# Mixture-of-experts layer in blocks of 64 slots on two column halves, three weight buffers for three queues of blocks

## What was changed

The slots are grouped into blocks of 64, and the array is worked as two column halves: in the gate and up products half 0 computes one half of the hidden units and half 1 the other, for the same 64 slots; in the down product the halves compute the two halves of the output columns. Blocks in expert order are cut into three queues of equal length, and steps take one block from each queue in turn; each queue has a weight buffer of its own (three instead of two), reloaded when the queue comes to another expert. The loop runs in iterations of six steps. Token rows are still gathered 128 at a time (two blocks), into one buffer instead of two; the result buffer is one instead of two, half as wide. The routing computes the queue order and the list of loads. The results are gathered back after the last store, all 28 in buffers of their own, and VectorE alone weighs and adds them. In the fence removed lines are mostly left out; they are in the listing above.

```diff
+G = 2
+BS = P // G
+LB = BS.bit_length() - 1
+NQ_W = 3
+FH, DH = FI // G, D // G
+N1 = 2 * FH
+MAX_BLOCKS = (T * TOPK + E * (BS - 1)) // BS
+MIN_BLOCKS = -(-T * TOPK // BS)
+RMAX = -(-MAX_BLOCKS // NQ_W)
+IT = G * NQ_W
+TPI = IT // G
+MAX_IT = -(-NQ_W * RMAX // IT)
...
+FILL = -(-(MAX_TILES - MIN_TILES) // HG)
+N_LOADS = E + NQ_W - 1
...
+        W2 = pm.put("W2", [P, NQ_W, W2_N])
+        assert w_base + 4 * W2_N <= w_free
+        bias3 = pm.put("bias3", [P, NQ_W, N1])
+        hs = pm.put("hs", [P, D])
+        hT2 = [pm.put(f"hT2{i}", [P, KC, P]) for i in range(TPI)]
+        gu = pm.put("gu", [P, N1])
+        act = pm.put("act", [P, FH])
+        actT = pm.put("actT", [P, FH // P, P])
+        ysb = pm.put("ysb", [P, DH])
         Gk = pm.put("Gk", [P, TOPK, MT])
         slot_i = pm.put("slot_i", [P, TOPK * MT], I32)
...
+        py = Plan(nc, w_base, w_base + 12 * W2_N)
+        yg = [[py.put(f"yg{m}{k}", [P, D]) for k in range(TOPK)] for m in range(MT)]
 
...
+            link(dve, ts(cnt_i[:, :], cnt[:, :], float(BS - 1), None, ALU.add))
+            link(dve, ts(nb_i[:, :], cnt_i[:, :], LB, None, ALU.arith_shift_right))
+            link(dve, ts(nt[:, :], nb_i[:, :], 1.0, None, ALU.max))
             for k in range(TOPK):
...
...
             sl = slot[:, :, :].rearrange("p k m -> p (k m)")
             link(dve, vt.tensor_copy(slot_i[:, :], sl))
+            link(dve, ts(srow_i[:, :], slot_i[:, :], LB, None, ALU.arith_shift_right))
+            dve.wait_ge(sem("m_fet"), 1)
+            ts(first_e[0:1, :], PS[0:1, 0, 0:NQ_W], float(E - 1), None, ALU.min).then_inc(sem("m_first"), 1)
+            link(dve, vt.tensor_copy(blk_f[:, :], srow_i[:, :]))
+            ts(que_f[:, :], blk_f[:, :], rounds[:, :], None, ALU.is_ge)
+            link(dve, stt(row_f[:, :], blk_f[:, :], -float(BS), sl, ALU.mult, ALU.add))
+            link(dve, stt(que_f[:, :], blk_f[:, :], rounds2[:, :], que_f[:, :], ALU.is_ge, ALU.add))
+            link(dve, ts(que_f[:, :], que_f[:, :], wrap[:, :], None, ALU.mult))
+            link(dve, stt(blk_f[:, :], blk_f[:, :], float(NQ_W), que_f[:, :], ALU.mult, ALU.add))
+            link(dve, stt(sl, blk_f[:, :], float(BS), row_f[:, :], ALU.mult, ALU.add))
+            link(dve, vt.tensor_copy(slot_i[:, :], sl))
             link(dve, ts(srow_i[:, :], slot_i[:, :], P - 1, None, ALU.bitwise_and))
...
             dve.wait_ge(sem("m_tet"), 1)
...
+            def load_gate_up(e, q):
+                sp.dma_start(W2[:, q, 0:W2_D], A["W2"][e, :, 0:W2_D]).then_inc(sem("m_wg"), 16)
+
+            def load_bias(e, q):
+                for g in range(G):
+                    sp.dma_start(bias3[g * BS:(g + 1) * BS, q, :],
+                                 A["b2"][e, g:g + 1, :].to_broadcast([BS, N1])).then_inc(sem("m_wg"), 16)
+
+            def load_down(e, q):
+                sp.dma_start(W2[:, q, W2_D:W2_N], A["W2"][e, :, W2_D:W2_N]).then_inc(sem("m_wd"), 16)
...
+            sp.wait_ge(sem("m_first"), 1)
+            sp.wait_ge(sem("moe_st0"), 16 * ((MT + 1) // 2))
+            sp.wait_ge(sem("moe_st1"), 16 * (MT // 2))
+            for q in range(1, NQ_W):
+                if q == 2:
+                    sp.wait_ge(sem("m_tab"), 1)
+                e = sp.value_load(first_e[0:1, q:q + 1], min_val=0, max_val=E - 1)
+                sp.wait_ge(sem("m_wg"), GU_INC * q)
+                load_gate_up(e, q)
+                load_bias(e, q)
+                if q == 2:
+                    sp.wait_ge(sem("m_gk"), TOPK)
+                sp.wait_ge(sem("m_wd"), DN_INC * q)
+                load_down(e, q)
+            with sp.Fori(NQ_W, N_LOADS) as i:
+                e = sp.value_load(load_i[0:1, 0, bass.ds(i, 1)], min_val=0, max_val=E - 1)
+                q = sp.value_load(load_i[0:1, 1, bass.ds(i, 1)], min_val=0, max_val=NQ_W - 1)
+                done = sp.value_load(load_i[0:1, 2, bass.ds(i, 1)], min_val=1, max_val=MAX_STEPS)
+                sp.wait_ge(sem("m_wg"), GU_INC * i)
+                sp.wait_ge(sem("m_gu"), done)
+                sp.dma_start(W2[:, bass.ds(q, 1), 0:W2_D].rearrange("p a n -> p (a n)"), A["W2"][e, :, 0:W2_D]).then_inc(sem("m_wg"), 16)
+                sp.wait_ge(sem("m_act"), done)
+                for g in range(G):
+                    sp.dma_start(bias3[g * BS:(g + 1) * BS, bass.ds(q, 1), :].rearrange("p a n -> p (a n)"),
+                                 A["b2"][e, g:g + 1, :].to_broadcast([BS, N1])).then_inc(sem("m_wg"), 16)
+                sp.wait_ge(sem("m_wd"), DN_INC * i)
+                sp.wait_ge(sem("m_y"), done)
+                sp.dma_start(W2[:, bass.ds(q, 1), W2_D:W2_N].rearrange("p a n -> p (a n)"),
+                             A["W2"][e, :, W2_D:W2_N]).then_inc(sem("m_wd"), 16)
+        def iterations(eng, one):
             eng.wait_ge(sem("m_tab"), 1)
...
+            def gather(t, k):
+                if not (isinstance(t, int) and t == 0):
+                    pool.wait_ge(sem("m_tp"), 2 * t)
+                nc.gpsimd.tensor_copy(idxc[k][:, :], idx[:, bass.ds(t, 1)]).then_inc(sem("m_ic"), 1)
+                pool.wait_ge(sem("m_ic"), t + 1)
                 pool.sem_inc(sem("m_go"), 1)
...
+            pool.wait_ge(sem("m_idx"), 1)
+            pool.wait_ge(sem("moe_st0"), 16 * ((MT + 1) // 2))
+            pool.wait_ge(sem("moe_st1"), 16 * (MT // 2))
+            gather(0, 0)
+            pool.wait_ge(sem("m_tab"), 1)
+            n_it = pool.value_load(np_i[0:1, 1:2], min_val=MIN_IT, max_val=MAX_IT)
+            ahead(0)
+            with pool.Fori(1, MAX_IT) as it:
+                with pool.If(it < n_it):
+                    ahead(it)
+            last = pool.value_load(np_i[0:1, 2:3], min_val=MIN_IT * IT - 1, max_val=MAX_STEPS - 1)
+            pool.wait_ge(sem("m_yo"), 16 * G * last + 16 * G)
+            for m in range(MT):
+                for k in range(TOPK):
+                    c = k * MT + m
+                    nc.gpsimd.indirect_dma_start(out=yg[m][k][:, :], out_offset=None, in_=y_d[:, :],
+                                                 in_offset=bass.IndirectOffsetOnAxis(ap=slot_i[:, c:c + 1].bitcast(U32), axis=0)).then_inc(sem(f"m_cg{m}"), 16)
         def moe_tensor(pe):
+            def turn(t, k, part):
                 if part == 0:
+                    pe.wait_ge(sem("m_hs"), 16 * t + 16)
+                if not (isinstance(t, int) and t == 0):
+                    pe.wait_ge(sem("m_tpe"), 2 * t - 1 + part)
                 for c in range(4):
                     cc = 4 * part + c
+                    mm = nc.tensor.transpose(PS[:, 6 + part, c * P:(c + 1) * P], hs[:, cc * P:(cc + 1) * P], ident)
                 mm.then_inc(sem("m_tp"), 1)
+            def gate_up(s, u, cs):
+                k, half, q = u // G, u % G, u % NQ_W
+                for c in cs:
+                    for g in range(G):
+                        o = c * 2 * FI + g * N1
+                        mm = nc.tensor.matmul(PS[g * BS:(g + 1) * BS, 2 + u % 2, :], hT2[k][:, c, half * BS:(half + 1) * BS],
+                                              W2[:, q, o:o + N1], start=c == 0, stop=c == KC - 1)
+                if cs[-1] == KC - 1:
+                    mm.then_inc(sem("m_gu"), 1)
+
+            def turn_act(s):
+                pe.wait_ge(sem("m_act"), s + 1)
+                for j in range(FH // P):
+                    mm = nc.tensor.transpose(PS[:, 0, j * P:(j + 1) * P], act[:, j * P:(j + 1) * P], ident)
+                mm.then_inc(sem("m_at"), 1)
+
+            def down(s, u, spare=1):
+                ready = pe.value_load(need_d[0:1, bass.ds(s, 1)], min_val=DN_INC, max_val=DN_INC * N_LOADS)
+                pe.wait_ge(sem("m_wd"), ready)
+                pe.wait_ge(sem("m_ate"), s + 1)
+                if not (isinstance(s, int) and s < 2):
+                    pe.wait_ge(sem("m_ye"), s - spare if spare else s)
                 for c in range(IC):
+                    g, j = c // (FH // P), c % (FH // P)
+                    for h in range(G):
+                        o = W2_D + c * D + h * DH
+                        mm = nc.tensor.matmul(PS[h * BS:(h + 1) * BS, 4 + u % 2, :], actT[:, j, g * BS:(g + 1) * BS],
+                                              W2[:, u % NQ_W, o:o + DH], start=c == 0, stop=c == IC - 1)
+                mm.then_inc(sem("m_y"), 1)
+
+            def one(it, u):
+                s, t = it * IT + u, it * TPI + u // G
+                head = isinstance(it, int) and it == 0
+                ready = pe.value_load(need_g[0:1, bass.ds(s, 1)], min_val=GU_INC, max_val=GU_INC * N_LOADS)
+                pe.wait_ge(sem("m_wg"), ready)
+                pe.wait_ge(sem("m_tpe"), 2 * t + 1)
+                if not (head and u < 2):
+                    pe.wait_ge(sem("m_act"), s - 1)
+                gate_up(s, u, range(0, KC // 2))
+                turn(t + 1, (u // G + 1) % TPI, u % G)
+                if not (head and u == 0):
+                    turn_act(s - 1)
+                pe.wait_ge(sem("m_tpe"), 2 * t + 2)
```

(195 more changed lines are left out.)

296 lines of the change are left out of this document (71 added, 225 removed).

## The program it belongs to

```python
B, S, H, E, K, I = (2, 1024, 1024, 32, 4, 512)
...
logits = x @ gate_w.T + gate_b
topk_logits, topk_idx = jax.lax.top_k(logits, K)
topk_weight = jax.nn.softmax(topk_logits.astype(jnp.float32), axis=-1)
...
gate = jax.lax.ragged_dot(xt, w_gate, group_sizes) + b_gate[gid]
up = jax.lax.ragged_dot(xt, w_up, group_sizes) + b_up[gid]
gate = jnp.minimum(gate, SWIGLU_LIMIT)
up = jnp.clip(up, -SWIGLU_LIMIT, SWIGLU_LIMIT)
glu = gate * jax.nn.sigmoid(SWIGLU_ALPHA * gate)
activated = (up + 1.0) * glu
outs = jax.lax.ragged_dot(activated, w_down, group_sizes) + b_down[gid]
...
y = jnp.sum(outs * topk_weight[..., None], axis=1).astype(x.dtype)
```

## Where the time went without the edit

| what | value |
| --- | --- |
| time, median of 3 runs | 4056.91 us (4052.0 to 4062.05) |
| the profiled execution, its own time | 4060.13 us |
| span in the profile | 4058.4 us, mean granted TensorE clock 0.974 |
| TensorE matmul busy | 94% of the span |
| gate and up products (L1415) | 1408 records, 32 for each tile: 44 tiles, 621.4 us busy |
| down products (L1435) | 704 records, 311.1 us busy |
| first gate and up product, last down product | 1418.9 us, 2391.5 us |
| first transposes of the next attention layer | 2426.9 us |
| DMA, 1850 to 2070 us | 358 GB/s, 16 engines busy for 0.90 of the time |

### Profiler output for the unedited kernel

The page is one execution under the profiler, slowest core; times in us unless marked ns, Lnnn a source line. Parts: engine busy times, 40 slices in busy tenths (PEclk is TensorE's granted clock), DMA queues, the critical chain, the costliest instruction groups (busy, mean ns, idle before and its releaser), DMA issues.

```text
span 4058.4 us, 38074 instructions
## 1 busy us (share of the span) xinstructions
PE 3798.8 (94%) x13030; PEld 1965.3 (48%) x13031; DVE 1896.1 (47%) x1571; ACT 881.5 (22%) x1403; POOL 810.3 (20%) x650
## 2 busy tenths in 40 slices
PE   7899999999999699999999969999999999899999
PEld 4454454455454344444444435545445454454554
DVE  7784484484475511111111143817538165663461
ACT  1220130131131111111111134315143152120110
POOL 5500300400400100000000150001000000693690
PEclk9999999999999699999999989999999999999999
DMA  5531231131121246858896455425244141230220
GB/s 187 216 123 48 63 119 55 47 112 47 54 99 80 103 185 245 339 227 359 358 363 254 152 193 189 153 83 176 72 158 158 61 150 49 109 138 33 109 109 33
DMA packets 91708, 589.16 MB, mean 145 GB/s; under 512 B 10152, under 2 KB 10280, under 8 KB 78176
## 3 DMA queue, kind: packets, MB, share of 16 engines
q1 hardware_dynamic: 53712, 445.07, 28.9%
q0 software_dynamic: 26128, 94.53, 7.2%
q10 hardware_dynamic: 11776, 48.24, 3.0%
HBM read 532.62 MB, written 55.18 MB: 145 GB/s over the span
## 4 chain that ended last, share of the span: by engine, by line
PE 77%; DVE 8%; issue 5%; POOL 5%; DMA 3%; ACT 1%; SPq 0%; ACTq 0%; DVEq 0%; POOLq 0%
PE PS L1415 15%; PE PS L706 11%; PE PS L692 11%; PE PS L826 8%; PE PS L1435 7%; PE PS L1792 4%; POOL gtq L1711 3%; PE PS L581 3%; PE PS L596 2%; PE PS L672 2%; PE PS L816 2%; DMA stg<-in_F 2%; DVE mx L991 2%; PE PS L1765 2%; PE PS L608 1%
## 5 line engine op out<-in xcount | busy, mean ns | idle before, releaser
L1415 PE MATMUL PS<-W,hT 128*128 x1408 | 621.4, 594 | 0.0
L692 PE MATMUL PS<-qc,kvT 128*128 128x400 f32 x1536 | 544.7, 506 | 7.8 <-ACT qc L851 4.8
L706 PE MATMUL PS<-Sb,kvN 128*128 128x400 f32 (+1 forms) x1536 | 532.4, 503 | 2.5 <-DVE qc L1007 2.5
L706 PEld LDWEIGHTS PS<-Sb,kvN 128*128 128x128 f32 (+1 forms) x1536 | 294.6, 192 | 233.0 <-issue 13.5
L991 DVE TENSOR_REDUCE mx<-Sb 128x400 f32<-128x2400 f32 x64 | 274.5, 4290 | 282.9 <-ACT Sb L931 282.9
L1415 PEld LDWEIGHTS PS<-W,hT 128*128 128x128 f32 x1408 | 261.7, 191 | 296.3 <-issue 296.3
L692 PEld LDWEIGHTS PS<-qc,kvT 128*128 128x128 f32 x1536 | 289.8, 193 | 222.6 <-issue 22.0
L1765 PE MATMUL PS<-xh,wq 128*128 128x400 f16 x2048 | 354.3, 335 | 18.7 <-DVE wq L1641 17.8
L1051 POOL TENSOR_TENSOR qrope<-rt,rt 128x400 f32<-128x400 f32 x192 | 206.0, 1095 | 827.0 <-DVE rt L968 827.0
L826 PE MATMUL PS<-wb,ctxl 128*128 128x512 f32 x768 | 331.7, 593 | 4.7 <-ACT ctxl L851 4.7
L1711 POOL TENSOR_SCALAR gtq<-stg,thr 128x1024 f16<-128x1024 f32 x96 | 311.4, 3256 | 114.6 <-DMA stg<-in_F 114.6
(11 more groups left out here) (233 smaller groups left out, 3769.2 us busy)
## 6 DMA issues: line engine op xcount, KB each, us to landing
W<-in_W SPq DMA_DIRECT2D x32, 4096.0 KB, 13.2
W<-in_W SPq DMA_DIRECT2D x32, 2048.0 KB, 16.8
kvT<-kvT_d SPq DMA_DIRECT2D x64, 768.0 KB, 6.0
kvN<-kvN_d SPq DMA_DIRECT2D x64, 768.0 KB, 4.4
stg<-in_F SPq DMA_DIRECT2D x32, 1536.0 KB, 6.2
absin<-in_F POOLq DMA_DIRECT2D x48, 512.0 KB, 4.3
hn<-in_F POOLq DMA_DIRECT2D x48, 512.0 KB, 3.9
y_d<-ysb ACTq DMA_DIRECT2D x44, 512.0 KB, 10.0
```

The lines of the kernel that those rows point to most:

```text
L692: mm = nc.tensor.matmul(PS[:, lc % 3, 0:GW], kvT[b % 2][:, dc, lc * P:(lc + 1) * P], qc[:, dc, b, :], start=dc == 0, stop=dc == CC - 1)
L706: mm = nc.tensor.matmul(PS[:, 6 + dc, 0:GW], kvN[b % 3][0:k, lc, dc * P:(dc + 1) * P], Sb[b % 3][0:k, lc, :], start=lc == 0, stop=lc == LC ...
L1415: mm = nc.tensor.matmul(PS[:, bank, :], hT2[q][:, c, :], W2[:, bass.ds(buf, 1), c * 2 * FI + g * FI:c * 2 * FI + (g + 1) * FI].rearrange(" ...
```

## Expected

TensorE was taken to set the loop's pace, with DMA about level. Steps of 723 to 789 us plus 60 of waits, against 964, then plus 36 of serial work: about 107 us less, 3950 us, range 3870 to 4045.

## Timing with the edit

Faster: a run takes 1.3% less time than it did.

The changed kernel took 4006.35 us (median of 4 runs, 4003.37 to 4015.74) against 4057.26 us for the kernel before on the same chip: a ratio of 0.987, 95% interval 0.9849 to 0.9891. The time lies in the forecast range, but it fell by 51 us where 107 us were forecast. The profiled executions have spans of 4007.3 and 4058.4 us.

A forecast was written before the change was run, and what follows sets the result against it.

The forecast's parts named there:

- TensorE's term: Expert loop: 66 or 72 steps of 10.95 us, 723 to 789 us, against 964 us for the old 44 tiles.
- Two halves at once: Gate, up and down products: two column halves really run at once, so a block of 64 slots costs half a step.
- The waits: Expert loop: 60 us allowed for rounds in which two or three queues change expert and loads start late.
- the way to a slower kernel: If the one token buffer binds, a step takes 15 us and the run about 4150 us; chance of slower 0.10.
- 357 GB/s: DMA rate late in the old loop; at it the new loop's 261 MB take 731 us, level with TensorE.
- The serial parts: Outside the loop: routing grows by some 8 us, and the combine, with 28 gathers issued 1.24 us apart, adds 28 us.

## Afterwards

### Why the forecast was wrong by half

**What decided the time.** "The loop" is the expert loop, from the first gate and up product to the last down product. TensorE's own work in it fell from 964 us (44 tiles at 21.91 us) to 810.5 us (72 steps at 11.26 us), by 153 us. Two thirds of that gain were given back: by waits in the loop, about 70 us; by the combine behind the loop, 27 us; by the longer routing ahead of it, 8 us. With 9 us that the old loop had beside its 964 us, at its ends, and 6 us lost in later layers, 51 us were left in the time. The forecast was 107 us. Its own terms add up to 112 us in the middle (756 us of steps, 60 of waits and 36 of serial work against 964), and nearly all of the difference to the 51 us is TensorE's term, 54 us too small; the waits were 10 us more than allowed.

The largest single loss, the waits, is explained for the greater part by a run. The change left one token buffer and one result buffer where the old kernel had two of each. With the token gather split so that each half has two steps to land, and with two result buffers instead of one, the loop fell from 880.7 to 839.5 us and the ratio to the old kernel from 0.987 to 0.9771 (intervals 0.9849 to 0.9891 and 0.9749 to 0.9793), 1% or 40 us. So some 41 of the 70 us came from two buffers that are one step deep, while transfers that share the DMA engines with a pair of weight loads took up to 15.6 us (gathers) and 14.5 us (stores) in the changed kernel, against a step of 11.26 us. Either repair alone gave ratios of 0.983 and 0.9845, whose intervals touch the changed kernel's.

**The step that failed: TensorE's term was mis-sized.** The forecast took 66 or 72 steps of 10.95 us, 723 to 789 us, in the middle 756. It was 810.5 us, 54 us more: 32 us because the loop ran 72 steps and not the middle of the two, and 22 us because a step took 11.26 us. The blocks are 67, one too many for 66, so five of the 72 steps (56 us) work on empty blocks; with the rounding changed so that one expert loses its last block, the loop ran 66 steps. And a step is not half an old one: its 48 records take the 10.3 us they should, but it keeps 0.96 us for six transposes, where an old step spent 1.3 us on twelve. At the change from 128x64 tiles to the full-width transposes the weight loads stand 0.81 us; in the old loop, which keeps to full width, they stand 0.24 us there (the first line is of the kernel before):

```profile
2070.82 0.14 PEld L1409 LDWEIGHTS PS<-cst,hs 128*128 128x128 f32 x1 [0.24 <-issue]
1595.94 0.42 PEld L1434 LDWEIGHTS PS<-cst,hs 128*128 128x128 f32 x4 [0.81 <-issue]
```

The Trainium skill's TensorEngine Tiling (Array Packing), section Key Properties, says: "Changing tiling mode (not just tile) drains the TensorE". The gaps of 0.81 us agree with it.

**Two halves at once: right.** Sixteen half-width records of 512 columns take 3.43 us, as long as eight full-width ones. The Trainium skill's TensorEngine Tiling (Array Packing), section Key Properties, says that different tiles can execute in parallel. The 3.43 us agree with it. The halves need not alternate for it: with each half's products in a row the step grew by 2 us only, not by 10.

**The waits: nearly the right sum, for the wrong reason.** 60 us were allowed for weights that come too late when two or three queues change expert. There were 70 us, but TensorE waited 38.2 us for token rows and not once for weights; that the sums lie so close is luck. With three smaller waits (6.8 us) TensorE stood 45 us in the loop. The other 25 us are for the most part its slower clock behind each wait: sixteen records take 4.4 to 5.8 us instead of 3.58, and the granted clock averaged 0.90 over the 17 us from 1615 us, where it was 1.00 before and after. The forecast named the one token buffer only as the way to a slower kernel, with every step late. In fact the median gather took 7.2 us, and 8 of 72 steps were over 14 us. Loads that came close together were behind it: the seven gathers of 14.1 to 15.6 us each had a 2 MB load issued 4.9 us before them and a 4 MB load between 2.0 us before and 3.6 us behind them; gathers with no load from 8 us before to 6 us behind landed in 4.2 to 8.9 us. Two gathers with such a pair, the 4 MB load 2.9 us behind, landed in 4.4 and 4.5 us, so the pair alone does not decide it.

**Steps and waits were no independent terms.** The forecast added them. With six steps fewer TensorE's own time fell by 67.5 us but the loop only by 31 us: the waits grew from 70 to 107 us, 36 us of them before the weights. Most of these came at the start of the loop, where the new count cut the queues at other experts. Had the 66 steps come true with this cut, the loop would still have been some 850 us, not 783.

**357 GB/s was no limit.** The forecast read the old plateau as the most that DMA moves. It equals the demand: 6.8 MB of weights and biases and 1 MB of tokens and results for each tile, in 21.9 us, while TensorE did not wait. Little was in hand all the same, as the 16 engines were busy for 0.90 of that time. The new loop has slices of 429 GB/s, and moves 274 GB/s on average. What bound at times was the landing time of one transfer among others.

**The serial parts: the right sum, in part for another reason.** Routing, from the first transposes of the layer to the first gate and up product, grew from 79.7 to 88.0 us; from the last down product to the next layer's first transposes it went from 35.4 to 62.3 us. Together 35 us, where 36 were forecast. For the combine the forecast counted the issue of 28 gathers, 1.24 us apart. But VectorE is the limit there, not the gathers: from 2321 to 2366 us it runs without a wait, four additions of 1.3 us and two statistics of 0.64 us for each of seven token tiles.

**Left open.** The loop (92 us less) and the serial parts (35 us more) make 57 us less, where the two profiles differ by 51. What lies behind the next layer's first transposes took 1629 us against 1623 before, and 1619 to 1632 us in the six runs, none of which touched it; this was not followed up. The 29 us that stay with both repairs are in part waits for weights (16.6 us on TensorE). An earlier start of the combine was not tried, nor a loop without the five empty steps.

### What to carry to other kernels

When a change halves the step, and takes the second copy of a buffer as well, that buffer has far less time to be filled or emptied; compare the slowest landing time, not the median, with the new step. Two such buffers can hide each other: here repair of the one whose wait ended last moved the wait to the other, so look at both before concluding that DMA bandwidth binds. A plateau of GB/s under an engine that never waits can be its demand; and the count of steps, with its rounding, should be had before a sum is made of it.

### What was not expected of the hardware

Products on one column half start while earlier ones of the other half are still queued: with eight records in a row for each half, records of two groups ran beside each other, each half at one per 0.43 us, and the step took 13.25 us where strict order would give about 21.6 (an estimate: 48 records of 0.43 us and 0.96 us of transposes). Behind waits of 2.1 to 6.2 us the first two to five of TensorE's pairs of records (one on each half) came about 0.85 us apart, the lower of its two levels (1.2 GHz), instead of 0.43 us, and a wait of 5.04 us cost the step 6.7 us.
